# Six copies of the projections' second half on GpSimd, rows kept in their weighing's step, x reloaded later in the last head

### What does this kernel compute?

```python
# x (2048, 256) fp32, adj (2048, 2048) of 0 and 1; 8 heads, KEY_DIM 64
def _L0_gnn_ref(node_matrix, adjacency_matrix, Wks, Wqs, Wvs, Wo):
    eye = jnp.eye(n, dtype=node_matrix.dtype)
    adj = jnp.maximum(adjacency_matrix, eye)
    q = jnp.einsum('nd,hdk->hnk', node_matrix, Wqs)
    k = jnp.einsum('nd,hdk->hnk', node_matrix, Wks)
    v = jnp.einsum('nd,hdk->hnk', node_matrix, Wvs)
    scores = jnp.einsum('hqk,hmk->hqm', q, k) * kd ** (-0.5)
    scores = scores + IDENTITY_BIAS * eye - MASK_VAL * (1.0 - adj)
    att = jax.nn.softmax(scores, axis=-1)
    return jnp.einsum('hqm,hmk,hko->qo', att, v, Wo)

def _L1_gnn_ref(x, adj, W, b):
    deg = adj.sum(axis=1)
    dis = (deg + EPS) ** (-0.5)
    a_norm = dis[:, None] * adj * dis[None, :]
    h = a_norm @ x
    return h @ W.T + b

h = jnp.maximum(_layernorm(x, axis=-1), 0.0)
x = x + _L0_gnn_ref(h, adj, Wks, Wqs, Wvs, Wo)
h = jnp.maximum(_layernorm(x, axis=-1), 0.0)
x = x + _L1_gnn_ref(h, adj, W, b)
return x
```

### What was edited?

For the second half of the projections (step 4 of the heads 0 to 6) the three copies of VectorE are made by GpSimd, after its own three. A row's result is kept in the step in which it was weighed, after the columns' evacuation and before the step's third job and VectorE's copies; in the last head it is kept a step later, as before. The four parts of x are read again at steps 12, 14, 16 and 18 of the last head instead of 6, 8, 10 and 12, in the order of their use, each with a semaphore of its own. The counts of the semaphores follow. `LATER` is empty, so the step in which a row is weighed stays.

```diff
--- before.py
+++ after.py
@@ -8,7 +8,7 @@
 ROW_TILES = 8
 STREAMED_ROWS = (2, 5, 7)
 FIRST_COLS = 5
-TO_EXP, TO_HI, TO_LOW, TO_TURN_HI, TO_TURN_LO, TO_WEIGH, TO_KEEP = 1, 2, 3, 3, 4, 7, 8
+TO_EXP, TO_HI, TO_LOW, TO_TURN_HI, TO_TURN_LO, TO_WEIGH = 1, 2, 3, 3, 4, 7
 OUT_STEP = 16
 STREAMS = 3
 OUT_ORDER = (8, 9, 10, 11, 0, 1, 2, 3, 12, 13, 14, 15, 4, 5, 6, 7)
@@ -106,6 +106,20 @@
     def rows_at(g, stage):
 
         return [r for r in range(RT) if ROW_STEP[r] + stage == g]
+
+    LATER = {}
+
+    def weigh_step(r):
+
+        return ROW_STEP[r] + TO_WEIGH + LATER.get(r, 0)
+
+    def weighed_at(g):
+
+        return [r for r in range(RT) if weigh_step(r) == g]
+
+    def kept_at(g):
+
+        return [r for r in range(RT) if weigh_step(r) + (weigh_step(r) >= ST * (H - 1)) == g]
 
     USES = sorted([(row_step(h, t, ST), "row", h, t) for h in range(H) for t in STREAMED]
                   + [(max_step(h, c, ST), "max", h, c) for h in range(H) for c in range(NCT)
@@ -200,7 +214,9 @@
         def qA(p): return packs[:, p, 2, :]
         def qB(p): return packs[:, p, 3, :]
 
-        def half_done(h, i): return 4 + 6 * (h - 1) + 3 * i if h >= 1 else 2 * i
+        def packs_count(h, i): return (h + 1 if h >= 1 else 0) + i
+
+        def half_done(h, i): return 4 + 9 * (h - 1) + 3 * i if h >= 1 else 2 * i
 
 
         def prob(s): return work[:, 1024 * (s % 2):1024 * (s % 2) + 1024]
@@ -337,7 +353,7 @@
         head_stored = [sem(f"head_stored{i}") for i in range(NB)]
         heads_again = [sem(f"heads_again{i}") for i in range(2)]
         resident_stored = sem("resident_stored")
-        x_again = sem("x_again")
+        x_again = [sem(f"x_again{b}") for b in range(NB)]
         out_stored = sem("out_stored")
         consts = sem("consts")
         order_dve = sem("order_dve")
@@ -506,10 +522,11 @@
                         sp.dma_start(w1_in, W1.rearrange("(t p) d -> p t d", p=P)).then_inc(late_loaded, 16)
                         sp.dma_start(bias, b1.rearrange("(a d) -> a d", a=1).to_broadcast([P, D]))\
                             .then_inc(late_loaded, 16)
-                    if h == H - 1 and s in (6, 8, 10, 12):
-                        part = slice((s - 6) // 2 * TB, (s - 4) // 2 * TB)
+                    if h == H - 1 and s in (12, 14, 16, 18):
+                        b = GROUPS[(s - 12) // 2]
                         sp.wait_ge(scores_ready, (H - 1) * ST)
-                        sp.dma_start(x2[:, part, :], x_rows[:, part, :]).then_inc(x_again, 16)
+                        sp.dma_start(x2[:, b * TB:(b + 1) * TB, :], x_rows[:, b * TB:(b + 1) * TB, :])\
+                            .then_inc(x_again[b], 16)
                     if h == H - 1 and s in (7, 9):
                         heads_back(kept_first, 0, (s - 7) // 2)
                     if h == H - 1 and s == 15:
@@ -571,6 +588,11 @@
                 if h >= 1:
                     g_.tensor_copy(qA(par)[64:128, cols], split_lo[0:64, :]).then_inc(packs_half, 1)
                     pool.wait_ge(packs_half, done + 3)
+                if h >= 1 and i == 1:
+                    g_.tensor_copy(kA(par)[0:64, cols], split_hi[64:128, :]).then_inc(packs_half, 1)
+                    g_.tensor_copy(kA(par)[64:128, cols], split_hi[64:128, :]).then_inc(packs_half, 1)
+                    g_.tensor_copy(qA(par)[0:64, cols], split_hi[0:64, :]).then_inc(packs_half, 1)
+                    pool.wait_ge(packs_half, done + 6)
 
             for i in range(2):
                 pack_second(0, i)
@@ -832,12 +854,12 @@
                     last = v.tensor_copy(qA(par)[0:64, cols], split_hi[0:64, :])
                     if h >= 1:
                         last.then_inc(packs_ready, 1)
-                        dve.wait_ge(packs_ready, 2 * h + i + 1)
+                        dve.wait_ge(packs_ready, packs_count(h, i) + 1)
                 else:
                     v.tensor_copy(qA(par)[64:128, cols], split_lo[0:64, :]).then_inc(packs_ready, 1)
-                    dve.wait_ge(packs_ready, 2 * h + i + 1)
-
-            PACK_AT = {1: (0, False), 4: (1, False)}
+                    dve.wait_ge(packs_ready, packs_count(h, i) + 1)
+
+            PACK_AT = {1: (0, False)}
 
             def drain(kind, h, i):
 
@@ -845,7 +867,7 @@
                 dve.wait_ge(aux_ready, n + 1)
                 if kind == "proj":
                     if h >= 1 or i > 0:
-                        dve.wait_ge(packs_ready, 2 * h + i)
+                        dve.wait_ge(packs_ready, packs_count(h, i))
                         dve.wait_ge(packs_half, half_done(h, i))
                     link(v.tensor_scalar(split_hi[:, :], aux_flat(n), 1.0 / WS, None, ALU.mult))
                     settle()
@@ -899,7 +921,7 @@
             def keep_row(r):
 
                 h, t = r // NR, r % NR
-                bank, _ = row_bank(ROW_STEP[r] + TO_WEIGH)
+                bank, _ = row_bank(weigh_step(r))
                 dve.wait_ge(row_weighed, r + 1)
                 if 1 <= h < H - 1:
                     dve.wait_ge(head_stored[t // TB], 16 * h)
@@ -1065,7 +1087,7 @@
                 for s in range(LAST_STEPS if last else ST):
                     n = ST * h + s
                     jobs = JOBS_AT[n] if s < ST else []
-                    for r in rows_at(n, TO_KEEP):
+                    for r in kept_at(n) if last else ():
                         keep_row(r)
                     for one in jobs[0:1]:
                         drain(*one)
@@ -1081,11 +1103,13 @@
                     if s == LAG - 1 and h >= 1:
                         dve.wait_ge(pv_done, h * ST)
                         evacuate(h - 1, NCB - 1)
+                    for r in kept_at(n) if not last else ():
+                        keep_row(r)
                     for k in splits_at(s) if last else ():
                         split_heads(k)
                     if last and out_index(s - 1) is not None:
-                        if out_index(s - 1) == 0:
-                            dve.wait_ge(x_again, 64)
+                        if out_index(s - 1) % TB == 0:
+                            dve.wait_ge(x_again[GROUPS[out_index(s - 1) // TB]], 16)
                         residual(out_index(s - 1))
                     for one in jobs[2:]:
                         drain(*one)
@@ -1154,7 +1178,7 @@
                                             start=(k == 0), stop=(k == len(steps) - 1))
                 elif kind == "max":
                     if i == 0:
-                        pe.wait_ge(packs_ready, 2 * h + 2)
+                        pe.wait_ge(packs_ready, packs_count(h + 1, 0))
                         if h >= 1:
                             pe.wait_ge(packs_half, half_done(h + 1, 0))
                     q = (NR + i // 2) * P
@@ -1200,7 +1224,7 @@
 
             def weigh_row(r):
 
-                bank, col_block = row_bank(ROW_STEP[r] + TO_WEIGH)
+                bank, col_block = row_bank(weigh_step(r))
                 par = r // NR % 2
                 pe.wait_ge(hi_turned[r % 2], 16 * (r // 2 + 1))
                 for half in range(2):
@@ -1344,7 +1368,7 @@
                         fill(*one)
                     if s < ST:
                         scores(h, s, 1)
-                    for r in rows_at(n, TO_WEIGH):
+                    for r in weighed_at(n):
                         weigh_row(r)
                     if last_one and out_index(s) is not None:
                         transpose_heads(out_index(s))
```

### What does the profiler show before the change?

How to read it: one execution, slowest core, us unless ns; L and a number is a source line. 1 busy time by engine, 2 the same in 40 slices (tenths; PEclk the granted TensorE clock), 3 DMA queues, 4 the chain that set the end, 5 groups by cost and what they waited for, 6 DMA issues and landing times.

```text
span 839.8 us, 22584 instructions
## 1 busy us (share of the span) xinstructions
PE 734.7 (87%) x9486; PEld 471.8 (56%) x9572; DVE 651.5 (78%) x1212; ACT 593.6 (71%) x558; POOL 509.1 (61%) x275
## 2 busy tenths in 40 slices
PE   2568889988988999899989998999899988589898
PEld 2334456555655665566547655665566655566455
DVE  7897888888788888878887879887887877565702
ACT  5876678777876887678767976886788988444310
POOL 1101776678568766866687668667867878833200
PEclk9768999999999999999999999999999999899999
DMA  9997679999987899789979996998899999882002
GB/s 282 389 425 284 174 176 189 197 158 180 197 189 169 163 204 198 157 161 205 203 152 188 192 200 153 179 210 177 167 212 224 210 233 218 189 152 50 1 26 76
DMA packets 332197, 157.59 MB, mean 188 GB/s; under 512 B 308288, under 2 KB 317376, under 8 KB 330048
## 3 DMA queue, kind: packets, MB, share of 16 engines
q1 hardware_dynamic: 332096, 156.14, 85.4%
HBM read 70.65 MB, written 14.16 MB: 101 GB/s over the span
## 4 chain that ended last, share of the span: by engine, by line
PE 59%; DVE 15%; POOL 9%; issue 6%; DMA 5%; ACT 4%; SPq 2%; DVEq 0%; POOLq 0%; ACTq 0%
PE aux_ps L1163 5%; PE aux_ps L1144 5%; POOL work L555 5%; PE aux_ps L1174 5%; DMA work<-work 4%; DVE work L888 4%; PE scores_ps L1247 4%; PE scores_ps L1248 4%; PE aux_ps L1178 4%; PE aux_ps L1316 3%; PE acc_ps L1216 3%; PE acc_ps L1214 3%; PE acc_ps L1215 3%; PE scores_ps L1249 3%; PE acc_ps L1270 2%
## 5 line engine op out<-in xcount | busy, mean ns | idle before, releaser
L555 POOL TENSOR_TENSOR work<-work 128x1024 f16<-128x1024 f32 x128 | 272.0, 2145 | 30.6 <-DMA work<-work 28.9
L592 POOL TENSOR_TENSOR work<-work 128x1024 f16<-128x1024 f32 x64 | 154.4, 2412 | 134.8 <-ACT work L712 134.7
L708 ACT ACTIVATE work<-scores_ps 128x1024 f32<-128x1024 f32 x128 | 130.5, 1020 | 124.3 <-PE scores_ps L1249 113.2
L871 DVE CUSTOM_DVE_ANT_0 aux_ps<-aux_ps,masks 128x1024 f32<-128x1024 f32 x120 | 147.0, 1232 | 53.3 <-PE aux_ps L1163 52.9
L888 DVE CUSTOM_DVE_ANT_0 work<-aux_ps,masks 128x1024 f32<-128x1024 f32 x128 | 156.0, 1219 | 20.5 <-POOL work L555 12.1
L712 ACT ACTIVATE work<-work 128x1024 f16<-128x1024 f32 x128 | 135.3, 1057 | 11.6
L1270 PE MATMUL acc_ps<-values,work 128*128 128x65 f16 x1024 | 122.6, 195 | 14.3 <-DVE head_out L911 7.4
L636 ACT ACTIVATE work<-work,row_shift 128x2048 f32<-128x2048 f32 x64 | 127.2, 1987 | 0.0
L1274 PE MATMUL acc_ps<-values,work 128*128 128x65 f16 x1024 | 122.9, 197 | 0.0
L1272 PE MATMUL acc_ps<-values,work 128*128 128x64 f16 x1024 | 122.3, 194 | 0.0
L1270 PEld LDWEIGHTS acc_ps<-values,work 128*128 128x128 f16 x1024 | 98.4, 100 | 41.4 <-issue 13.6
(11 more groups left out here) (168 smaller groups left out, 1438.1 us busy)
## 6 DMA issues: line engine op xcount, KB each, us to landing
masks<-mask_rows SPq DMA_DIRECT2D x83, 512.0 KB, 4.3
work<-in_adj_dram SPq DMA_DIRECT2D x16, 1024.0 KB, 8.6
mask_rows<-packs SPq DMA_DIRECT2D x8, 512.0 KB, 6.8
mask_rows<-masks SPq DMA_DIRECT2D x8, 512.0 KB, 5.8
heads_kept<-head_out SPq DMA_DIRECT2D x28, 128.0 KB, 4.2
work<-work SPq DMA_TRANSPOSE x192, 4.3
work<-in_x_dram SPq DMA_DIRECT2D x4, 512.0 KB, 5.4
packs<-in_x_dram SPq DMA_DIRECT2D x4, 512.0 KB, 4.5
```

Source lines behind the costliest of these rows:

```text
L555: g_.tensor_tensor(row_lo_sb[:, cols], row_prob(r)[:, cols], row_hi_sb(r)[:, cols], ALU.subtract).then_inc(row_lo, 1)
L592: g_.tensor_tensor(prob_lo(n), prob(s), prob_hi(n), ALU.subtract).then_inc(lo_pool, 1)
L871: v.tensor_tensor_reduce(out=aux_flat(n), in0=aux_flat(n), in1=rows[:, half * HALF:(half + 1) * HALF], scale=1.0, scalar=-3e38, op0=ALU.ad ...
```

### How long did it take before?

| | |
|---|---|
| time, median of 3 | 849.17 us (844.02 to 850.32) |
| profiled execution: time; span | 841.5 us; 839.8 us |
| granted TensorE clock, mean | 0.961 |
| busy: TensorE, VectorE, ScalarE, GpSimd | 87%, 78%, 71%, 61% |
| 507 to 517 us (steps 4 and 5 of a head): TensorE, VectorE, GpSimd busy | 7.58, 9.68, 8.20 of 10.00 us, clock 0.92 |
| 517 to 526 us (steps 6 and 7) | 8.92, 7.44, 7.43 of 9.00 us, clock 0.90 |
| 526 to 535 us (steps 8 and 9) | 8.94, 7.25, 5.93 of 9.00 us, clock 1.00 |

### What was expected?

The main loop was taken as bound mostly by TensorE, with nothing won back after a stall. Sum: 849 + 9 (drain less kept rows, 7 heads) + 5 (clock) - 4 (last head) = 859 us, range 842 to 872.

### Did it help?

New time over old: 1.0306, so slower.

The changed kernel takes 873.92 us (median of 4, 870.34 to 875.68) against 847.88 us (median of 4) for the kernel before: ratio 1.0306, 95% interval 1.0253 to 1.0359. It is slower. The profiled execution after has a span of 868.5 us against 839.8 us, 28.7 us more.

What follows compares the result with a forecast made beforehand.

Steps and rivals of the forecast that it cites:

- Main cause: Step 6, heads 0 to 6: three GpSimd copies, 3.3 us, ahead of its subtraction move the buffer's release from 516.86 to near 520.1.
- 2.5 us later: Step 6, heads 0 to 6: VectorE's second drain of the row ends near 523.7 instead of 521.2, delaying TensorE's next fill.
- I estimate another 0.7 us a head: TensorE's longer idle lowers its granted clock, share 0.90 before, where the work is then urgent: +5 us in all.
- The kept rows: Step 2: VectorE's first copies, 1.3 us, no longer precede the row TensorE waits for; gives back about 1.2 us a head.
- The later reload of x: Last head: rows wait for GpSimd and transposes queued with the reload; moving it wins perhaps 4 us, some lost after step 12.
- The fast rival: TensorE runs ahead by 3.3 us, absorbing GpSimd's delay; only kept rows and last head count: 837 us; over 1% faster 0.15.

### Why was the prediction half right?

The forecast was slower, 859 us from 849 us, in a range up to 872 us; measured were 873.9 us from 847.9 us. Direction and main mechanism were right. Of the sum, the terms for the drain and for the clock were too small, the gain of the kept rows was counted for one head too many, and the 4 us of the last head did not show.

- **Main cause.** It was forecast that three more copies on GpSimd would push back its low part of a row, which releases the buffer that VectorE drains into at step 6. That is what happened and what costs the time: VectorE's wait for this rose from 12.1 to 57.6 us, and the drain started 3.2 us later, counted from the same point of the head; behind it TensorE's products ran at the lower clock level and lost another 1.6 to 2.6 us a head. With only these copies moved the kernel took 881.7 us against 844.8 us; with only these copies put back, and the rest of the change kept, 837.0 us.
- **"2.5 us later"**, forecast for the end of the second drain of the row at step 6, was the first term that was mis-sized: it is 3.2 us. The 1.2 us for VectorE's subtraction between the two drains was that of a quiet step. Here it takes 1.87 us after and 1.88 us before (from 518.17), each time with a subtraction of GpSimd's at its side; that this is what slows it is argued, not tested. So the second drain starts 2.9 us behind the first, before as after.
- **"I estimate another 0.7 us a head" for the clock** was the step that failed most. The trace shows 2.0 us in the head looked at (its drain of the row starts at 517.02 before and 542.48 after) and 1.6 to 2.6 us in the seven: between the row's drain at step 6 and the second drain of the column maxima at step 7 the lag grows from 3.2 to 5.2 us, with the granted clock at 0.50 and 0.62 of full speed in these 10 us. The two drains of the maxima lie 4.5 us apart instead of 2.8 us. A product of 512 columns follows the last one after 0.43 us instead of 0.22 us there. With 44 products put into the stall to keep TensorE busy, the release was as late and the clock stayed at 1.00 through it. In the three heads of seven where it stayed there also behind the next, shorter stall, the lag remained 3.2 us and the two drains lay 2.8 us apart again. That kernel took 861.1 us. The page "TensorE: Matmul & The Clock Gate" of the Trainium skill, section "What's actually happening", gives two levels, 1.2 and 2.4 GHz, the lower after idling; the trace agrees, with 0.50 granted behind a stall of 5.4 us.
- **Why the clock cost more than before.** The kernel before also lost clock at this place, in that head 0.55 for 3.8 us behind a stall of 2.4 us. But the row's drain waited for GpSimd's release at the same moment (516.86), so it was hidden: two other heads of that trace kept a clock of 1.00 behind the same stall and throughout, and their second drain of the maxima came at the same 20.8 us. After the change the slow stretch lies behind the release, where TensorE sets VectorE's pace.
- **The kept rows** were to give back 1.2 us a head, since VectorE's first copies no longer stand before a row that TensorE waits for. They gave 1.1 us, but in six heads and not in the seven of the forecast: with this and the later reload alone six heads took 480.7 us instead of 487.3 us, and the two halves of the projection lie 15.4 us apart instead of 16.5 us. In head 0 there is no earlier row to keep.
- **The later reload of x** was to win some 4 us in the last head. The forecast looked for it in VectorE's waits for GpSimd's low part of a row, and in the last head these stayed at 10.3 us before and 10.2 us after. Whether it won time elsewhere can't be told. The part of the trace behind the last head's projections, less the stall in it, took 255.1 us before and 259.8 us with the copies moved alone, both with the early reload; with the late reload four kernels took 251.7, 257.0, 257.6 and 260.3 us. With the copies put back the kernel gained 7.9 us, of which 6.6 us are the kept rows; the interval leaves an estimate of 0 to 6 us for the reload. No run changed it alone.
- **The fast rival**, that TensorE absorbs the delay by running ahead, was wrong: it runs ahead only to the next buffer that VectorE has to drain, and stands 5.4 us there.

The sum with the measured terms: 5.1 us (the mean lag of the heads) x 7 - 1.1 us x 6 = 29 us, against 10 us forecast. The two profiled spans differ by 28.7 us, the medians by 26.0 us. That the first two agree so well is luck: even ahead of the first of these stalls the trace after is 1.35 us behind, and the last head scatters by several us.

Placing the same three copies behind the row's low part gave 863.3 us against 844.8 us: TensorE then waits 3.0 to 3.8 us for the copies instead. At both places the move failed on the same engine. It is not that GpSimd is slow at such a copy: it needs 1.04 us where VectorE needs 0.9 to 1.2 us. But GpSimd had no gap from its subtraction in step 4 to the one in step 5, while VectorE, with its 3.3 us of copies, came free at 516.9 us, just when GpSimd's release came anyway.

### What carries over to other kernels?

Before moving work off a busy engine, look at that place in the timeline, and not at the share of the span: GpSimd was busy 61% overall, yet from its copies to the row's subtraction it had not one free microsecond. A stall of the matrix engine is to be charged twice, once for the wait and once for the slower products behind it, if those products are what the next engine waits for. Keeping a result as soon as it is there, ahead of copies that nobody waits for yet, is nearly free and gave 6.6 us here, 0.8%.

### What did the runs show of the hardware?

- The same copy of 64 x 1024 in 16 bits took VectorE 0.42 us when GpSimd was idle (step 1) and 0.92 to 1.17 us while GpSimd was at work (step 4): the 0.92 us beside the end of its subtraction, the two of 1.17 us beside its copies. GpSimd's copies took 1.05 to 1.13 us beside VectorE's and 1.03 to 1.04 us without them. So of the 3.3 us that the change took from VectorE, an estimate of 2 us (3.3 less three times 0.42) had come from both engines working at once.
- The first of the copies behind the row's low part took 1.91 us, the next two 1.04 and 1.03 us. VectorE's subtraction ran beside the first of them for 1.0 us; that this held it up isn't shown.
- Two inputs of 128 x 1024 in 32 and 16 bits took GpSimd 2.1 us in the median and 3.1 us at 544.37 in the kernel after, with VectorE's subtraction at its side. The "GPSIMD Engine Reference" of the Trainium skill, section 3.1, gives 2.6 cycles per element for two inputs, by its 1.2 GHz an estimate of 2.2 us for 1024; the trace agrees with 2.1 us.
- With the long stall filled by products, a second stall of 2.0 us stayed in every head. Behind the same stall, after the same instructions, the granted clock was 1.00 in one head and 0.51 in another; three of the seven heads kept it high. In the kernel before, behind the same stall of 2.4 us, it was 0.55 in the head shown and 1.00 in three others. So a single head doesn't tell what a short stall costs.
